# A two-block graph network on one core: late norms, low halves, degrees and weight bounds leave the preamble for steps 0 and 1

## What was changed

- Preamble: the norms of tiles 15 to 24, the statistics of tiles 20 to 24 and the low halves of pieces 1 to 4 go to step 0 (pieces 3 and 4 were there before). The high halves of pieces 0 and 1 go from VectorE to ScalarE. The first 15 norms, the first counts and the second split of the keys are reordered.
- Step 0: without the counts below each threshold, the window sums, the degrees, the weight bounds on ScalarE and the first weight turns.
- Step 1: takes all of these. Its accumulator is another bank than chunk 0's, so its aggregation does not wait for `aggT` of chunk 0. The first dense layer of chunk 0 stands behind tile 18 (it was behind tile 6), the second behind tile 24 (it was behind tile 12).
- SyncE: the rows of `ha` are stored as the pieces come, and the turned rows of chunk 0 are loaded ahead of the inverse degrees.

```diff
-MOMENTS = ((0, 10), (10, 15), (15, 25))
-ON_DVE = 2
+MOMENTS = ((0, 10), (10, 20), (20, 25))
 def acc1(c, slow):
-    return 3 if isinstance(c, int) and not slow and c in (2, 4, 6) else 2
+    return 3 if isinstance(c, int) and not slow and c in (1, 3, 5) else 2
...
 # VectorE, steps 0 and 1
 def first1():
     build_a(1, True)
     build_b(1, True)
-    belows()
-    build_c(1, True, 0, 1)
-    lows(3)
-    build_c(1, True, 1, 3)
-    lows(4)
-    degrees_of_windows()
-    build_c(1, True, 3, 7)
+    lows(1)
+    last_moments()
+    build_c(1, True, 0, 1)
+    lows(2)
+    build_c(1, True, 1, 3)
+    lows(3)
+    build_c(1, True, 3, 5)
+    lows(4)
+    build_c(1, True, 5, 7)
+
+def second1():
+    build_a(2, True)
+    build_b(2, True)
+    belows()
+    build_c(2, True, 0, 2)
+    degrees_of_windows()
+    build_c(2, True, 2, 3)
+    weights_dve(dve, 0)
+    own_sum(1, 0, turned1)
+    build_c(2, True, 3, 4)
+    weights_dve(dve, 1)
+    dve.wait_ge(sem("inv_out"), 16)
+    nc.vector.memset(zboth.rearrange("p (t n) -> p t n", n=PT)[:, :, P:PT], 0.0)
+    agg_out(0, True)
+    build_c(2, True, 4, 7)
+    own_sum(1, 1, turned1)
...
 # ScalarE, step 0
 def first1():
-    build(1, True, 0, 8)
-    weights_act(act)
-    turned_out(act, 0, 4)
-    build(1, True, 8, 12)
-    turned_out(act, 3, 5)
-    build(1, True, 12, 16)
-    turned_out(act, 4, 6)
-    build(1, True, 16, S - 1)
+    for t in range(15, S):
+        build(1, True, t - 15, t - 15)
+        norm(act, t, t + 1)
+    for i in range(10, 13):
+        build(1, True, i, i)
+    build(1, True, 12, S - 1)
...
 # TensorE, step 0 and step 1
             last = aggregate(bank(2), ha, D, 0, 0, True, i)
-            if i == 8:
-                window_sums(pe)
...
+    wait_past(pe, "p1_agg_out", c - 1)
+    aggregate(acc, ha, D, 0, c, full, 0)
+    if second:
+        pieces(1, 7)
+        window_sums(pe)
+        pieces(7, 10)
+        pe.wait_ge(sem("inverse"), 1)
+        bounds_hidden(pe)
+        pieces(10, 14)
+        bounds_z(pe)
+        pe.wait_ge(sem("wt"), 3)
+        turn_weights(1, 5)
+        turn_weights(2, 6)
+        pieces(14, 19)
+        pe.wait_ge(sem("wt"), 5)
+        pe.wait_ge(sem("absw"), 2)
+        hidden1(c - 1, True)
+        pieces(19, S).then_inc(sem("p1_agg"), 1)
+        pe.wait_ge(sem("scale3"), 2)
+        second1(c - 1, True)
+        return
...
 # VectorE, preamble
-    for i in range(6):
+    for i in range(8):
         onehot(i)
     dve.wait_ge(sem("k_int"), 2)
     split(lk, QW, NPAD)
...
 # ScalarE, preamble: pairs of evictions with norms between them
-    norm(act, 0, 3)
+    norm(act, 0, 2)
...
-    norm(act, 24, 25)
+    norm(act, 14, 15)
+    pair(10)
     pair(11)
...
 # TensorE, preamble
-    counts(0, 2)
+    counts(0, 4)
     pe.wait_ge(sem("relative"), QG)
```

More of the change, by code:

```diff
@@ L162, in sage_program @@
         var0, nmean0, rstd0, nmr0, mhalf0 = (lay(S, F32)[0:P] for _ in range(5))
+        padk = lay(256, F32)
+        assert o[0] <= 2 * 3 * S * C
+        o[0] = 2 * 3 * S * C
         k_i, n_i = (lay(NPAD, I32) for _ in range(2))
-        padk = lay(256, F32)
         kn = lay(NPAD, F16)
@@ L286, in store_weights, with turn_own @@
                 sp.dma_start(wt_d, wt_s).then_inc(sem("wt_out"), 16)
+            def turn_own(ph, c, hd, into):
+                for k in range(2):
+                    sp.dma_start_transpose(into[k], hd[ds(c * C, 512), k * D:(k + 1) * D]).then_inc(sem(f"p{ph}_hT"), 16)
             if not slow:
+                rows_out(sp, 1, S // PIECE)
+                sp.wait_ge(sem("h0_rows"), 16 * (S // PIECE))
+                turn_own(1, 0, hs_d1, turned1)
                 sp.wait_ge(sem("inverse"), 1)
@@ L306, in load_inv @@
                              inv_d[ds(c * C, width(full))].partition_broadcast(128)).then_inc(sem(p + "inv"), 16)
-            def turn_own(ph, c, hd, into):
-                for k in range(2):
-                    sp.dma_start_transpose(into[k], hd[ds(c * C, 512), k * D:(k + 1) * D]).then_inc(sem(f"p{ph}_hT"), 16)
             def spread(ph, hs, w, hd):
@@ L330, in sp_layers @@
             if slow:
-                sp.wait_ge(sem("h0_rows"), 16 * 3)
+                sp.wait_ge(sem("h0_rows"), 16)
             spread(1, ha, D, hs_d1)
@@ L334, in sp_layers @@
             if not slow:
[L335 to L338, removed]
+                sp.wait_ge(sem("p1_h0T"), 1)
+                turn_own(1, 1, hs_d1, turned1)
             def next_inv(c, nxt):
@@ L359, in step1 @@
                 next_inv(c, True)
-                sp.wait_ge(sem("p1_h0T"), c + 1)
-                turn_own(1, c + 1, hs_d1, turned1)
                 if isinstance(c, int) and c == 0:
                     store_weights()
-                    sp.wait_ge(sem("h0_rows"), 16 * (S // PIECE))
                 else:
+                    sp.wait_ge(sem("p1_h0T"), c + 1)
+                    turn_own(1, c + 1, hs_d1, turned1)
                     self_rows(c - 1, True)
@@ L618, in lie_below, with stats, moments, last_moments @@
             return nc.vector.tensor_scalar(below[j], v, float(j * S), None, ALU.is_lt, **sums)
+        def stats(lk, t0, t1):
+            for t in range(t0, t1):
+                if t in (0, XA):
+                    nc.vector.wait_ge(sem("x_in_b" if t else "x_in_a"), 32)
+                last = nc.vector.bn_stats(bns0[:, 6 * t:6 * t + 6], xs0[:, t * D:(t + 1) * D])
+            lk(last)
+        def moments(lk, a, b):
+            for t in range(a, b):
+                last = nc.vector.bn_aggr(mv0[:, 2 * t:2 * t + 2], bns0[:, 6 * t:6 * t + 6])
+            lk(last)
+            mv2 = tiles(mv0, 2)
+            nc.vector.tensor_scalar(var0[:, a:b], mv2[:, a:b, 1], 1e-5, LN_SCALE ** -2, ALU.add, ALU.mult).then_inc(
+                sem("n_var"), 1)
+            nc.vector.tensor_scalar(nmean0[:, a:b], mv2[:, a:b, 0], -1.0, None, ALU.mult).then_inc(sem("n_var"), 1)
+        def last_moments():
+            lk = Link(nc.vector, "dve_m")
+            stats(lk, *MOMENTS[2])
+            moments(lk, *MOMENTS[2])
         def lows(j):
             t = slice(PIECE * j, PIECE * j + PIECE)
[L623 to L628, removed]
+            nc.vector.wait_ge(sem("n_high"), j + 1)
             nc.vector.tensor_tensor(h0v[:, t, 1, :], tiles(xs0, D)[:, t, :], h0v[:, t, 0, :], ALU.subtract).then_inc(sem("n_low"), 1)
@@ L748, in slow1, with step1 @@
                 low(c, full)
-            def step1(c, full, nxt, second=False):
+            def step1(c, full, nxt):
                 if nxt is not None:
@@ L756, in step1 @@
                     build_b(c + 1, nxt)
[L757 to L772, removed]
+                    build_c(c + 1, nxt, 0, 2)
+                if c is not NFULL:
+                    self_out(c - 2, True)
+                    z_low(c - 2)
+                if nxt is not None:
+                    build_c(c + 1, nxt, 2, 4)
                 if c is not NFULL:
@@ L784, in first1 @@
                 build_b(1, True)
+                lows(1)
+                last_moments()
+                build_c(1, True, 0, 1)
[8 more added lines that the diff above has]
+                build_b(2, True)
                 belows()
-                build_c(1, True, 0, 1)
-                lows(3)
-                build_c(1, True, 1, 3)
-                lows(4)
+                build_c(2, True, 0, 2)
                 degrees_of_windows()
-                build_c(1, True, 3, 7)
+                build_c(2, True, 2, 3)
[8 more added lines that the diff above has]
+                own_sum(1, 1, turned1)
             slow_reset(1)
             if slow:
-                for j in range(3, S // PIECE):
+                for j in range(1, S // PIECE):
                     lows(j)
@@ L801, in dve_layers @@
                 first1()
-                step1(1, True, True, second=True)
+                second1()
                 for c in range(2, NFULL - 1):
@@ L956, in norm @@
                     last.then_inc(sem("n_relu"), 1)
-                    if t // PIECE < ON_DVE:
-                        continue
                     act.wait_ge(sem("n_relu"), t // PIECE + 1)
@@ L995, in group @@
                                          ACT.Copy).then_inc(sem("evicted"), 1)
+                if a == b:
+                    group(a, a % 2)
+                    return
                 if a == 0:
@@ L1040, in whole, with step1 @@
                     part(c, full)
-            def step1(c, full, nxt, second=False):
+            def step1(c, full, nxt):
                 if nxt is not None:
                     build(c + 1, nxt, 0, CUT1)
-                if second:
-                    turned_out(act, 1, 3)
                 relu(c - 1, True)
@@ L1051, in step1, with second1 @@
                 z_out(c - 1, True)
[L1052 to L1056, removed]
+                if nxt is not None:
                     build(c + 1, nxt, CUT2, S - 1)
             def first1():
-                build(1, True, 0, 8)
+                for t in range(15, S):
```

(86 more changed lines are left out.)

## The program it belongs to

```python
h = relu(layernorm(x))
agg = segment_sum(h[src], dst) / max(deg, 1)          # block 0, layer 1
h1 = relu(concat([h, agg]) @ W1 + b1)
agg = segment_sum(h1[src], dst) / max(deg, 1)         # block 0, layer 2
x = x + log_softmax(concat([h1, agg]) @ W2 + b2)
h = relu(layernorm(x))
h = relu(mean(h) @ Wl0.T + bl0 + h @ Wr0.T)           # block 1
h = relu(mean(h) @ Wl1.T + bl1 + h @ Wr1.T)
x = x + relu(h @ Wa.T + ba) @ Wb.T + bb
```

## Baseline

| | |
|---|---|
| time, median of 3 runs | 582.16 us (581.2 to 583.94) |
| profiled execution, its own time | 581.62 us |
| its span | 579.8 us |
| TensorE busy | 533.5 us (92%) |
| VectorE busy | 235.1 us (41%) |
| ScalarE busy | 194.6 us (34%) |
| preamble, up to the first matmul of step 0's counts | 0 to 49.28 us |
| step 0, up to the end of its last tile | 49.28 to about 70.3 us |
| step 1 | about 70.3 to 98.9 us |

### Profiler output for the unedited kernel

How to read it: one execution, slowest core, us unless ns; L and a number is a source line. 1 busy time by engine, 2 the same in 40 slices (tenths; PEclk the granted TensorE clock), 3 DMA queues, 4 the chain that set the end, 5 groups by cost and what they waited for, 6 DMA issues and landing times.

```text
span 579.8 us, 8982 instructions
## 1 busy us (share of the span) xinstructions
PE 533.5 (92%) x2918; PEld 278.8 (48%) x2918; DVE 235.1 (41%) x515; ACT 194.6 (34%) x350; POOL 25.3 (4%) x37
## 2 busy tenths in 40 slices
PE   1357989999999989999999999999999999999996
PEld 0245645555544554544544444644545454454555
DVE  6898886686766315766532111110000001010001
ACT  1587866576763312444621112201000010100011
POOL 4420000000000000001000000000000000000000
PEclk9999999999999999999999999999999999999999
DMA  3811232311203234433337555531110112111011
GB/s 90 202 20 49 60 60 91 82 37 54 73 19 91 57 87 116 122 105 112 85 99 192 153 148 145 142 84 40 30 39 28 47 36 53 35 35 53 18 32 29
DMA packets 72886, 44.27 MB, mean 76 GB/s; under 512 B 36058, under 2 KB 72389, under 8 KB 72725
## 3 DMA queue, kind: packets, MB, share of 16 engines
q1 hardware_dynamic: 71132, 42.66, 28.2%
q10 hardware_dynamic: 1561, 0.84, 0.5%
q0 software_dynamic: 160, 0.33, 0.2%
HBM read 19.68 MB, written 16.79 MB: 63 GB/s over the span
## 4 chain that ended last, share of the span: by engine, by line
PE 83%; DVE 6%; DMA 4%; issue 3%; ACT 2%; SPq 1%; POOL 1%; ACTq 0%; DVEq 0%; POOLq 0%
PE ps L1209 53%; PE ps L1226 20%; PE ps L1163 6%; PE ps L1495 2%; DVE hs_b L595 2%; SPq L355 1%; DMA hs_b<-z_d 1%; DMA adj<-key_d,adj 1%; DMA invc<-inv_d 1%; DMA z_d<-zT 1%; POOL adj L1564 1%; PE ps L1424 1%; ACT adj L1679 1%; ACT adj L994 1%; DMA adj<-in_dst_dram 1%
## 5 line engine op out<-in xcount | busy, mean ns | idle before, releaser
L1209 PE MATMUL ps<-adj,hs_b 125*128 (+2 forms) x1050 | 203.6, 351 | 0.0
L1209 PE MATMUL ps<-adj,hs_a 125*128 125x500 f16 (+2 forms) x700 | 158.4, 354 | 0.1
L1209 PEld LDWEIGHTS ps<-adj,hs_b 125*128 125x128 f16 x1050 | 96.3, 97 | 103.9 <-issue 6.6
L595 DVE TENSOR_TENSOR hs_b<-iota,hs_b 128x1024 f16<-128x1024 f16 x150 | 96.5, 688 | 24.3 <-PE ps L1163 23.4
L1163 PE MATMUL ps<-hs_b 128*128 128x125 f16 x625 | 69.4, 235 | 23.4 <-DVE hs_b L595 13.5
L994 ACT ACTIVATE adj<-ps 125x500 f32 (+2 forms) x150 | 80.5, 544 | 23.8 <-PE ps L1163 17.1
L1163 PEld LDWEIGHTS ps<-hs_b 128*128 128x128 f16 x625 | 47.1, 104 | 71.7 <-DVE hs_b L595 40.7
L1209 PEld LDWEIGHTS ps<-adj,hs_a 125*128 125x128 f16 x700 | 58.8, 98 | 40.2 <-issue 5.0
L1148 ACT ACTIVATE actT<-ps,col 128x500 f32<-128x500 f32 (+1 forms) x14 | 8.9, 635 | 148.0 <-PE ps L1226 148.0
L941 DVE TENSOR_TENSOR hs_a<-ps,hs_a 125x512 f32<-125x512 f32 (+1 forms) x7 | 4.4, 635 | 128.0 <-PE ps L1495 128.0
L1226 PE MATMUL ps<-aggT,wts 128*128 128x500 f32 (+1 forms) x112 | 44.5, 540 | 0.0
(11 more groups left out here) (159 smaller groups left out, 319.5 us busy)
## 6 DMA issues: line engine op xcount, KB each, us to landing
invc<-inv_d SPq DMA_DIRECT2D x24, 250.0 KB, 3.5
h_d<-actT SPq DMA_DIRECT2D x6, 500.0 KB, 3.2
wts<-h_d SPq DMA_DIRECT2D x6, 500.0 KB, 4.0
hs_d<-hs_a SPq DMA_DIRECT2D x5, 312.5 KB
z_d<-zT SPq DMA_DIRECT2D x6, 256.0 KB, 2.1
self_d<-hs_b SPq DMA_DIRECT2D x6, 250.0 KB, 2.1
hs_b<-self_d SPq DMA_DIRECT2D x6, 250.0 KB, 4.0
hs_b<-in_x_dram SPq DMA_DIRECT2D x6, 250.0 KB
```

The lines of the kernel that those rows point to most:

```text
L595: last = nc.vector.tensor_tensor(onehots[slot], iota2.unsqueeze(1).to_broadcast(shape), keys[:, ds(g * 4, 4), :].unsqueeze(2).to_broadcast ...
L1209: last = nc.tensor.matmul(acc[:, 0:n], hs[:, ds(s * (2 * w) + part * w + h * 128, 128)], adj[0:P, ds(c * (S * C) + s * n, n)], start=(isin ...
```

## A guess before measuring

ScalarE was taken to set the preamble's end, TensorE steps 2 to 7 and later phases. Preamble -5.2, step 0 +0.7, step 1 +1.3 gave -3.2 us, a little more with good packing: 578.5 us, range 573.5 to 582.5.

## On the chip

The edit saved 0.84% of the run time.

| | before | changed |
|---|---|---|
| time, median of 6 runs each | 583.39 us (581.2 to 584.14) | 577.91 us (576.67 to 580.08) |
| ratio of changed to before | | 0.9916, 95% interval 0.9896 to 0.9937 |
| profiled execution, its own time | 581.62 us | 577.56 us |
| its span | 579.8 us | 575.8 us |
| first count of step 0 | 49.28 us | 44.10 us |

Step 0 ends with its last tile, step 1 with the first count of step 2. The last four rows give the difference of the two spans, 4.0 us: -5.18 + 0.43 + 1.23 - 0.48. The gain is made in the preamble, and a third of it is handed back in steps 0 and 1.

A forecast was written before the change was run, and what follows sets the result against it.

The forecast's parts named there:

- ScalarE sets the end of the preamble; both queues shrink alike: Preamble: ScalarE sets its end; ScalarE loses about 4.3 us, VectorE 4.7 us; 5.2 us off with the reordered front.
- The front of the preamble packs better: Front of the preamble: norms and counts reordered, within the 5.2 us taken off; a little more if it packs well.
- Step 0 grows by 0.7 us: Step 0: with norms on the first ten tiles ScalarE needs about 1 us a tile, adding 0.7 us.
- Step 1 no longer waits for the aggregate of chunk 0: Step 1: its wait for the aggregate of chunk 0 goes away; no size of its own given.
- Step 1 grows by 1.3 us because VectorE takes over the degrees: Step 1: VectorE takes belows and degrees, about 3 us, beside weight scales that held TensorE 2.27 us; 1.3 us more.
- The late dense layers cannot cover the early gaps: Step 1: dense layers, 3.5 us each, behind tiles 18 and 24, cannot cover early gaps; part of 1.3 us.
- The way to slower, inverse degrees that come late: Step 1: late inverse degrees hold VectorE, dense layers run alone; some 7 us against 5.2, about 584 us; slower 0.11.
- The later phases pass the shift on: Steps 2 to 7 and the later phases: they are TensorE's and pass the shift on, no term of their own.

## Afterwards

### Why the prediction was right, and where its reasons were not

The prediction took 5.2 us off the preamble, added 0.7 us in step 0 and 1.3 us in step 1 and said 578.5 us. The kernel took 577.91 us, 0.84% less than before (interval 0.63 to 1.04%). The main cause of the gain is that the preamble, in which the first chunk of the adjacency is counted, ends earlier: the first count of step 0 moved from 49.28 to 44.10 us, 5.18 us, since ten norms left ScalarE's queue and two copies, two subtractions and the statistics and moments of five tiles left VectorE's. Steps 0 and 1 took 0.43 and 1.23 us of it back. The sign and the sizes came out, but in all three terms the size is in part luck: parts that the prediction did not have made up the difference.

In the kernel before, this pair of evictions on ScalarE is the one that the first count of step 0 needs; it ended at 49.14 us:

```profile
48.15 0.99 ACT L1679 ACTIVATE adj<-ps 125x1000 f16<-125x1000 f32 x1
```

ScalarE in step 0 of the changed kernel, an eviction and a norm while TensorE runs at its half clock (1.2 GHz in place of 2.4), and the same later:

```profile
45.97 0.59 ACT L1021 ACTIVATE adj<-ps 125x500 f16<-125x500 f32 x1 [0.29 <-PE ps L1205]
46.46 0.48 ACT L982 ACTIVATE hs_b<-hs_b,adj 125x128 f32<-125x128 f32 x1
...
52.06 0.57 ACT L1021 ACTIVATE adj<-ps 125x500 f16<-125x500 f32 x1
52.52 0.49 ACT L982 ACTIVATE hs_b<-hs_b,adj 125x128 f32<-125x128 f32 x1
52.91 0.58 ACT L1021 ACTIVATE adj<-ps 125x500 f16<-125x500 f32 x1
```

- **ScalarE sets the end of the preamble; both queues shrink alike.** Right for the kernel before: its first count began 0.14 us after the end of that pair. With the norms (and the moments that they need) put back alone it stood at 48.36 us, 4.26 us later than in the changed kernel; with VectorE's 3.3 us put back alone, of which about 2.5 stand ahead of the last counts, at 46.34, 2.24 us later. The two add up to more than the gain because they are rival limits: each alone would have kept the preamble long. With both cut, neither sets the first count of step 0: it began 1.36 us after the evictions that it needs had ended. With TensorE's branch (the choice between the fast and the general path) merely taken four counts earlier, that count moved to 43.07 us, again 0.14 us behind its evictions. So about 1 us of the shed work was still covered by TensorE's way into the step's code. That the predicted 5.2 us met the measured 5.18 is luck in part: the pair of evictions moved by 6.40 us, from 49.14 to 42.74, and the branch, for which the prediction had nothing, kept 1.22 of them.
- **The front of the preamble packs better.** With the old order there the first count came 0.82 us later. In that profile step 0 was 0.77 us shorter, but this is not the front's doing: all of it lies in the first six tiles (5.57 us against 6.34), of which fewer ran at TensorE's half clock (1.2 GHz in place of 2.4), and behind them both kernels took 15.09 us. By the medians the old front cost 1.8 us (579.73 us). So the new order is worth about 0.8 us of the 5.18, and about 1 us of the medians stays unexplained.
- **Step 0 grows by 0.7 us.** It grew by 0.43, but from larger parts than the prediction had. Behind the first six tiles, where the clock plays no part, it took 14.60 us before, 15.09 in the changed kernel and 13.18 with the norms and the last moments out of it. So these cost step 0 about 1.9 us, and the window sums, degrees and weight bounds, which left it, had cost about 1.4. The prediction's 1 us a tile on each of ten tiles missed twice: an eviction and a norm took 0.86 us together (52.06 to 52.91), and in the first four tiles, which went at 1.25 us by TensorE's half clock, ScalarE waited for TensorE all the same (0.29 us), so the norms there cost nothing.
- **Step 1 no longer waits for the aggregate of chunk 0.** This bought nothing that shows. Before, TensorE filled the time between the two steps with bounds and turned weights, without idle time.
- **Step 1 grows by 1.3 us because VectorE takes over the degrees.** The size came out, 1.23 us; the reason failed. With the masks, sums and degrees put back in step 0, step 1 was 0.47 us shorter, all of it TensorE's busy time: TensorE stood idle for 3.45 us with them and 3.47 without. Step 0 was charged 0.66 us for them behind its first six tiles, and the kernel took 577.2 us, no measurable difference. The other 0.76 us stay, half as busy and half as idle time. The weight scales open a gap of 1.62 us (2.27 before), and ScalarE's pass over the weights, which had stalled step 0 for 1.0 us, now stalls step 1 (0.7 us, and 1.0 with the degrees out of it). Where the busy half comes from stays open. Work moved from one of these steps to the other is charged about the same in both.
- **The late dense layers cannot cover the early gaps.** Not borne out. With the first layer behind tile 6 again (and the degrees in step 0) step 1 took 30.39 us against 29.82 with the late one. That run had a wait of 2.46 us for turned rows in it, so it does not prove the late place better either.
- **The way to slower, inverse degrees that come late.** It did not happen. Their load was issued at 77.20 us and took about 3.3; VectorE reached the scaling of chunk 0 at 81.68, some 1.2 us after they had landed.
- **The later phases pass the shift on.** Right but for 0.48 us, 480.46 and 479.98 us, whose cause is not known.

The two half-undone kernels agree in the total. At the start of step 2 the kernel with the norms back is 1.8 us behind the changed one and that with VectorE's work back 1.6 us, by time 2.0 and 2.2 us. The median of the changed kernel lies 5.5 us below the one before, the spans differ by 4.0; the interval of the ratio, 3.7 to 6.1 us of 583.39, just holds the lower. Fifteen later executions of the kernel before had a median of 582.03 us, 4.1 us above the changed kernel's, so the 4.0 us of the spans is the safer figure.

### What to carry to other kernels

Where three engines pass a ring of buffers round, work taken from one of them pays only down to the queue of the next, and then only down to costs that do not shrink, here TensorE's way through a branch: size all of these before choosing what to move. Work moved from a stretch in which all engines are full to another full one is charged there again: here the ten norms and the moments that they need moved the first count by 4.26 us and cost the next step about 1.9. It pays by the difference alone. A wait that the profile puts down to an engine should be checked against that engine's own timeline: here the one-hot had been ready for 2 us. And where two profiles are compared over a stretch at whose start TensorE runs at its half clock, the tiles at that clock should be set apart first: here they differed by up to 0.8 us between kernels with the same work in them.

### What the runs showed of the hardware

TensorE's way from its last count ahead of a branch to its first one behind it took 2.03 us in the changed kernel, and 1.83 us (old order at the front), 2.15 (VectorE's work back), 2.03 (degrees in step 0) and 2.00 (first dense layer early) in four variants with the branch in the same place, though all that the count waits for had been ready for over a microsecond where that was read. With the branch taken while counts were still to come, the idle time there was 0.35 us and that ahead of the step 0.88 us. The DMA view of the changed kernel from 42 to 43 us has one packet on an instruction queue:

```profile
q8 instruction: 1, 0.02, 7.2%
```

With the early branch this packet came between 40 and 41 us. The Trainium skill, "Runtime: NRT & Kernel Launch", section "Instruction fetch mechanics", says that a taken branch to code outside the engine's window makes it fetch a page by DMA before it goes on. The packet agrees with that in kind, but not in every kernel in time. The kernel before has it between 44 and 45 us, ahead of its last counts. The kernel with the old order at the front has it between 37.5 and 38 us,

```profile
q8 instruction: 1, 0.02, 16.2%
```

over 5 us ahead of its gap of 1.83 us, in which there is none. So most of the 2 us can be there without such a packet, and no run here shows whose packet it is.

TensorE lost its full clock in that gap. Its windows in the changed kernel (length, TensorE's busy time, granted clock, DMA share, GB/s):

```profile
40.00:42.00 2.00, 1.07 (x12) 1.00 0.12 27
42.00:44.00 2.00, 0.07 (x2) 0.59 0.35 85
44.00:46.00 2.00, 1.90 (x11) 0.50 0.27 75
...
48.00:50.00 2.00, 2.00 (x17) 0.71 0.26 76
50.00:52.00 2.00, 1.35 (x14) 1.00 0.19 46
```

At 0.50, which is 1.2 GHz, the two matmuls of a tile took 1.03 us, later at 2.4 GHz 0.58 us:

```profile
44.48 1.03 PE L1251 MATMUL ps<-adj,hs_a 125*128 125x500 f16 x2
...
50.02 0.58 PE L1251 MATMUL ps<-adj,hs_a 125*128 125x500 f16 x2
```

The first tiles of step 0 went at 1.25 us each and not at 0.66. How many did so differs from profile to profile: the first six tiles took 6.40 us before, 6.34 in the changed kernel, 5.81 with the norms back and 5.56 to 5.62 in the other five, where six at full clock would be 3.96. There is one profile of each, so whether this goes with the kernel or with the single execution stays open. The kernel before had the same slow start (1.03 us from 49.75 to 54.3 us), with a granted clock of 1.00 in its windows: there the durations tell it and the column does not. The Trainium skill, "TensorE: Matmul & The Clock Gate", section "Part 1: The HAM clock gate", has 1.2 GHz as the resting level that activity lifts; the durations of both kernels agree.
